# Sending the row of maxima ahead of the other transfers of an attention unit

### Which function is being tuned?

```python
x = x + _L0_xattn_ref(_layernorm(x, axis=-1), ctx_512, ctx_512)
x = x + _L0_ffn_ref(_layernorm(x, axis=-1), gate_w, w1, w2, w3, sw1, sw2, sw3)
# attention, x (4, 512, 512), context (4, 512, 128):
scores = jnp.einsum('bkgsd,bktd->bkgst', qh, kh) * scale
attn = jax.nn.softmax(scores, axis=-1)
out = jnp.einsum('bkgst,bktd->bkgsd', attn, vh)
# experts, w1 and w3 (8, 512, 352), w2 (8, 352, 512):
y = jnp.einsum('eth,ehd->etd', jax.nn.silu(h) * u, w2)
routed = jnp.einsum('etd,te->td', y, combine)
```

### What was edited?

In SyncE's loop over the units, `send_row(u + 1)` is moved from behind `load_x(u)` and `load_unit(u + 3)` to their front. The transfers and their waits stay the same.

```diff
                     send_row(0)
                     for u in range(UNITS):
+                        if u + 1 < UNITS:
+                            send_row(u + 1)
                         if u:
                             load_x(u)
                         if u + 3 < UNITS:
                             load_unit(u + 3)
-                        if u + 1 < UNITS:
-                            send_row(u + 1)
                         if u:
                             store(u - 1)
                     store(UNITS - 1)
```

### What did one profiled run look like?

The page is one execution under the profiler, slowest core; times in us unless marked ns, Lnnn a source line. Parts: engine busy times, 40 slices in busy tenths (PEclk is TensorE's granted clock), DMA queues, the critical chain, the costliest instruction groups (busy, mean ns, idle before and its releaser), DMA issues. The chain is left out here.

```text
span 970.7 us, 17626 instructions
## 1 busy us (share of the span) xinstructions
PE 786.2 (81%) x5808; PEld 369.9 (38%) x5809; DVE 525.2 (54%) x889; ACT 464.1 (48%) x903; POOL 432.5 (45%) x324
## 2 busy tenths in 40 slices
PE   2459898798879787979585898988989889898891
PEld 1312222222222222222153454555555555555550
DVE  8978898879678696977185322222222222222220
ACT  4527787667667585868543222332322232222320
POOL 5658757576867757685000566112111121111211
PEclk9999999989789897999877999999999999999997
DMA  7651444525254463536383777444333443434355
GB/s 251 204 200 57 122 119 135 141 78 140 79 143 104 107 144 96 141 88 161 78 267 140 235 195 198 74 76 75 65 66 65 76 67 65 73 65 77 65 104 157
DMA packets 86357, 116.34 MB, mean 120 GB/s; under 512 B 39960, under 2 KB 51224, under 8 KB 86192
## 3 DMA queue, kind: packets, MB, share of 16 engines
q0 software_dynamic: 19248, 53.96, 26.0%
q1 hardware_dynamic: 66480, 61.42, 21.4%
q10 hardware_dynamic: 576, 0.26, 0.1%
HBM read 65.50 MB, written 54.18 MB: 123 GB/s over the span
## 5 line engine op out<-in xcount | busy, mean ns | idle before, releaser
L408 DVE TENSOR_REDUCE nmax<-psM 128x2 f32<-128x1024 f32 x256 | 301.9, 1220 | 64.7 <-PE psM L299 64.3
L483 ACT ACTIVATE pr<-psS 128x512 f32<-128x512 f32 x512 | 276.2, 592 | 108.5 <-PE psS L322 106.4
L984 POOL DMA_INDIRECT sum_scratch<-yo,num x55 | 85.9, 1561 | 287.3 <-ACT yo L1119 279.3
L333 PE MATMUL psO<-pr,va 128*32 128x256 f32 x2048 | 173.1, 412 | 7.9 <-ACT ot L497 7.1
L1035 PE MATMUL psH<-W,xh 128*128 (+1 forms) x440 | 143.2, 332 | 23.0 <-issue 20.5
L1035 PE MATMUL psU<-W,xh 128*128 (+1 forms) x440 | 143.3, 332 | 0.0
L299 PE MATMUL psM<-ks,qs 48*128 48x512 f16 x512 | 111.3, 419 | 28.3 <-DVE ob L422 20.2
L322 PE MATMUL psS<-qs,ks 49*128 49x512 f16 x512 | 110.0, 407 | 27.7 <-DMA qs<-nrow 27.7
L1106 ACT ACTIVATE sg<-psH 128x352 f32<-128x352 f32 x55 | 25.5, 464 | 205.8 <-PE psU L1035 205.8
L1225 DVE CAST num<-xt 128x1 int32<-128x1 f32 x55 | 8.4, 153 | 201.8 <-DMA sum_scratch<-yo,num 201.8
L558 POOL TENSOR_TENSOR W<-wst,w_scale 128x1408 f16<-128x1408 f32 (+2 forms) x36 | 71.9, 1998 | 102.5 <-DMA wst<-in_L_ffn_w_dram 96.5
(11 more groups left out here) (137 smaller groups left out, 917.0 us busy)
## 6 DMA issues: line engine op xcount, KB each, us to landing
xt<-slots_in_scratch SPq DMA_DIRECT2D x55, 258.0 KB, 2.6
wst<-in_L_ffn_w_dram POOLq DMA_DIRECT2D x16, 704.0 KB, 10.2
slots_in_scratch<-zrow POOLq DMA_DIRECT2D x32, 322.5 KB, 6.9
q_scratch<-W SPq DMA_DIRECT2D x12, 512.0 KB, 4.6
qs<-q_scratch SPq DMA_DIRECT2D x64, 96.0 KB
slots_in_scratch<-xn SPq DMA_DIRECT2D x16, 258.0 KB, 4.1
W<-in_x_dram SPq DMA_DIRECT2D x16, 256.0 KB, 8.1
ob<-in_x_dram SPq DMA_DIRECT2D x32, 128.0 KB, 2.3
```

The source lines that it names most:

```text
L333: last = nc.tensor.matmul(psO[32 * g:32 * g + 32, cols], va[:, u // UN * ST + t, k * VW:k * VW + 32], pr[:, t % 2, g, cols], start=(t == 0 ...
L408: nc.vector.tensor_reduce(to, psM[:, at % 2], AX.X, ALU.max, negate=True).then_inc(s_mfree, 1)
L483: nc.scalar.activation(pr[:, t % 2, g], psS[at % 3][:], ACT.Exp, scale=SCALE / Q_SCALE).then_inc(s_sfree, 1)
L984: nc.gpsimd.indirect_dma_start(out=sum_d, out_offset=bass.IndirectOffsetOnAxis(ap=num[:, i % 2].bitcast(U32), axis=0), in_=yo[:, i % 2], i ...
```

### How fast was the old version?

| what | value |
|---|---|
| time, median of 3 runs | 979.18 us (975.67 to 988.68) |
| the profiled execution's own time | 972.41 us |
| its span | 970.7 us |
| TensorE busy | 786.2 us (81%) |
| VectorE busy | 525.2 us (54%) |
| ScalarE busy | 464.1 us (48%) |
| GpSimd busy | 432.5 us (45%) |
| mean granted clock of TensorE | 0.933 |

### What happened to the run time?

Slower: a run takes 3.1% more time than it did.

| | before | after |
|---|---|---|
| time, median | 983.93 us (975.67 to 998.57) | 1012.53 us (1002.72 to 1017.35) |
| the profiled execution's own time | 972.41 us | 1010.47 us |
| its span | 970.7 us | 1008.7 us |
| units of attention, first copy of the row to last addition to x | 402.6 us | 438.1 us |
| waits of TensorE for the row of maxima | 27.7 us, 9 | 10.6 us, 8 |

The change makes the kernel slower: the ratio is 1.0307, with an interval of 1.0175 to 1.0439. That is clear of noise; whether it is more than 2% the interval leaves open. Runs over 1.5% above the fastest of their kernel are left out of the ratios and of differences between medians, among them 998.57 us here, without which the median before is 979.18 us, and 971.17 and 982.1 us further down. In the two traces 35.5 us of the 38.0 us of their spans lie in the units of attention.

A forecast was written before the change was run, and what follows sets the result against it. In attention, TensorE was taken to keep the pace of VectorE's maxima, 11.3 us a unit, plus waits. Gaining nine times 1 us and losing 20 to 35 us gave about 15 us slower, 994 us, 8 in 10 between 973 and 1022.

The forecast's parts named there:

- Slower, by loads that lose their lead: Attention units: unit loads issued 4 us later in an ordinary unit fall behind GpSimd's bursts; about 15 us slower, 994 us.
- These nine waits should mostly go: TensorE's nine waits for the row of maxima at unit starts, 27.7 us, mostly vanish as the row goes 3.8 us earlier.
- A wait of 4.38 us becomes one of about 3.3 us: At unit starts behind a burst, TensorE waits for the unit loads instead of the row, about 3.3 us instead of 4.38.
- a gain of 9 us: Nine waits at unit starts, each shortened by 1 us; all that the earlier row was predicted to gain.
- Three to five such waits of 4 to 7 us: Unit loads formerly ahead of a burst fall behind it: three to five new TensorE waits, 20 to 35 us with slow clock.
- The loads were taken to land in time wherever no burst lay ahead: Attention units without a burst: the prediction's sum counted no wait of TensorE for the unit loads there.
- The slow clock behind a wait: TensorE's clock is granted at half after a long wait; counted within the 20 to 35 us of new load waits.
- The other side: Unit loads still land in time; the 27.7 us and their slow clock go: about 950 us; over 2% faster given 0.06.

### Why was the prediction right in its direction and short in its sum?

The cause of the loss is the lead of the unit loads, the four transfers with the queries and keys of three units ahead. Behind the row's copy they are issued about 4.5 us later in a unit that lasts 11.3 us, and land behind the point where TensorE reads them, the first maxima of the next unit. With x back in front and only the loads moved behind the row, the kernel took 1008.33 us; with the loads first and the row still ahead of x, 972.75 us. The changed kernel took 1012.53 us and the kernel before 979.18 us. How the loss is made up, by the length of the units in the traces:

| GpSimd's transfers beside the units | order before | changed order | difference |
|---|---|---|---|
| none after the first two units | 359.3 us | 373.4 us | 14.1 us |
| a quarter of each expert's first two matrices, zero fills one at a time until the last eight | 365.2 us | 391.7 us | 26.5 us |
| all | 402.6 us | 438.1 us | 35.5 us |

- **Slower, by loads that lose their lead.** Forecast 994 us, about 15 us slower; measured 1012.53 us, 33.4 us slower by the medians. The direction and the mechanism held, and the size was about half. The time lies inside the stated range of 973 to 1022 us, in part by luck: two terms of the sum missed in opposite directions, as told below.
- **"These nine waits should mostly go"**, the waits for the row of maxima. They did not: 10.6 of 27.7 us are left, in eight waits. The row went out earlier, 0.29 us behind the start of its copy where it had been 4.02 us (309.52 and 309.23 after, 318.27 and 314.25 before), though in an ordinary unit before it had been only 0.67 us (343.73 and 343.06). But a burst of GpSimd's, three zero fills and two weight loads issued in a row, holds SyncE's transfers for longer than that: in the 8 us from 310 to 318, GpSimd's queue moved 1.59 MB and SyncE's 0.02 MB. The row issued from 309.52 let TensorE start only at 318.30.
- **"A wait of 4.38 us becomes one of about 3.3 us"**, where the burst lies as it did. This step failed. Behind the burst of 308.88, like the one in the stretch read for the prediction, TensorE now stops for 0.40 us for the row and 5.07 us for the loads, 5.47 us together. Two terms make the difference. The loads were taken to be wanted about 1 us behind the unit's start, and they are wanted 0.4 us behind it (327.70 and 327.30 before). And the burst did not lie as it did: its weights were issued 0.35 us ahead of the row's copy for 2.34 us, and the loads landed 14.53 us behind the start of that copy, where the row had landed 13.05 us behind it. In the seven bursts with weights that stop TensorE for 2 us or more, the weights went out 0.7 us ahead of the copy on average, 2.6 us before the change; why they come later in the unit is not shown. Over the eight bursts that brought a wait of 3.5 us or more for the loads, these waits come to 36.8 us; with the row's 10.6 us that is 47.4 us, against 27.7 us before. So instead of a gain of 9 us there was a loss of 19.7 us. The prediction named the weights alone as the burst; the fills ahead of them are 0.99 of its 2.43 MB.
- **"Three to five such waits of 4 to 7 us"** for loads that newly fall behind a burst, with the slow clock 20 to 35 us (five times 7 us is 35 us before any slow clock). They did not come as further waits: seven bursts with weights stop TensorE for 2 us or more, as seven did before, and one of fills alone. The other eleven waits for the loads, all but one under 1 us, make 6.4 us.
- **The loads were taken to land in time wherever no burst lay ahead.** This unwritten part of the sum was wrong. With no GpSimd transfer beside the units after the first two, 24 units still waited 0.5 us each, 12.0 us in all. The four loads (288 KB) took 7.1 us from first issue to landing, behind a slice of x, and the new place leaves them a little less. With x ahead of the row and the loads behind it, the waits for the loads outside the bursts fell to 0.7 us, and those at the bursts stayed (38.5 us for the loads and 8.6 us for the row).
- **The slow clock behind a wait** was seen again: 0.50 to 0.55 in the stretches behind the long waits. Over 72 to 420 us the granted clock fell from 0.93 to 0.89. The waits grew by 26.1 us and the units by 35.5 us; that the clock makes the 9.4 us between them fits, but no run took the clock by itself.
- **The other side**, loads that still land in time and 950 us, did not come about.

The rival explanation, that x and the store were held back by SyncE's wait for the row's copy (215.9 us in all), is out: the order with x first and the loads late lost as much, the order that holds x behind the row but sends the loads first lost nothing, and in the changed kernel's trace VectorE's addition to x waits for no transfer. The first idea of the experiments, that a large burst has to lie ahead of the loads, fell as well: with the bursts cut up the loss in the units was still 26.5 us.

### What carries over to other kernels?

In an ordered queue of transfers, write beside each one when it can be issued, how long it takes to land and when its reader comes; moving a transfer that waits to the front takes its wait from the lead of all behind it. Here the transfer with a late source (the row) belongs behind those that are ready, and the loads with 7 us to land belong in front; with the loads first, then the row, then x, the kernel took 972.75 us. A small wait in nearly every unit with no GpSimd transfer on the queues shows that the lead is gone before contention adds to it.

### What did the runs show of the hardware?

A queue that has issued first can keep another one nearly still. From 314 to 318 us in the kernel before, GpSimd's queue is the only one with packets (packets, MB, their summed time as a share of 16 engines), though five of SyncE's transfers were issued in these 4 us:

```profile
q0 software_dynamic: 146, 0.54, 101.7%
```

The slice of x that SyncE issued at 314.26 landed 9.6 us later; the median of such slices is 2.3 us. The Trainium skill, "DMA: Bandwidth & Descriptors", section "Queues, rings and completion order", says that each DMA engine takes turns between the queues that have work for it, a packet at a time. With turns like that some of SyncE's packets would be expected in this stretch, if its transfers had reached the engines by then; the trace shows none, and no run shows why.

The unit loads use few engines: with the burst over and little but these loads left, the DMA share was 0.20 to 0.22, near 3 of 16 engines (0.19), at 70 to 79 GB/s (321 to 323 us after the change). The Trainium skill, the same page, section "Why a DMA increments its semaphore by 16 and not by 1", says that the number of engines is the largest one up to 16 that divides the slowest dimension of both sides of the transfer. The queries and keys are read as three planes into 48 rows, so three engines would follow, and the trace agrees with its 0.20.
